# Value products written to all four partition quadrants by PE, in place of loads that replicate the values

### What does this kernel compute?

```python
# x: (4, 512, 128); 16 heads of 8; hidden 512
def ffn(x):     # ternary weights
    h = layer_norm(x, ln1_g, ln1_b)
    h = gelu(h @ ternary(w1).T + b1)
    h = layer_norm(h, ln2_g, ln2_b)
    return h @ ternary(w2).T + b2

def attention(x):
    q, k, val = heads(x @ Wq + bq), heads(x @ Wk + bk), heads(x @ Wv + bv)
    pos = heads_of(sinusoid(512, 128) @ Wp + bp)
    score = ((q + u) @ k.T + relative_shift((q + v) @ pos.T)) / sqrt(8)
    out = softmax(score) @ val
    return merge(out) @ Wo + bo

x = x + 0.5 * ffn(layer_norm(x))
x = x + attention(layer_norm(x))
x = x + 0.5 * ffn(layer_norm(x))
```

### Which lines change?

PE computes each block of 32 tokens four times, each time into another 32 partitions of PSUM: a group is 128 tokens, 16 products of a 32-column stationary operand with the 128 columns of Wv. There are 16 groups, two of them at each of three steps in the feed-forward part and ten at its last steps. ScalarE copies the even groups from PSUM to `v_rep`, the vector engine the odd ones. The sixteen loads and the bias additions are gone. One product gives bv @ Wo, and the vector engine adds it to the row of bo. GpSimd spreads head 0 as well.

```diff
+V_GROUPS = 4 * B
+V_EARLY = 6
...
+        def v_bank(n):
+            return 2 + n % 2 if n < V_EARLY else 2 + (n - V_EARLY) % 4
+        def v_groups(step):
+            early = [k + 1 for k in QK_STEPS if QK_STEPS[k] < B - 1]
+            if step in early:
+                return range(2 * early.index(step), 2 * early.index(step) + 2)
+            return range(V_EARLY, V_GROUPS) if step - 1 in QK_STEPS else ()
+        def v_tiles(n):
+            return v_rep[:, 4 * n:4 * n + 4, :].rearrange("p a n -> p (a n)")
...
@@ sync
-            sp.wait_ge(ff[0]["x_new"], NT)
-            sp.wait_ge(v_ready, B)
-            vr = v_rep[:, :, :].rearrange("p (t k) n -> p t k n", k=4)
-            for quad in range(4):
-                for kq in range(4):
-                    sp.dma_start(vr[32 * quad:32 * quad + 32, :, kq, :],
-                                 v_sb[32 * kq:32 * kq + 32, :, :]).then_inc(v_rep_in, 16)
             for b in range(B):
                 sp.wait_ge(u_out[b], 32)
                 stage_content(sp, 1, 1, b, staged[1])
@@ gpsimd
-            pool.wait_ge(v_rep_in, 16 * 16)
+            for par in range(2):
+                pool.wait_ge(v_copied[par], V_GROUPS // 2)
+            spread_v(0, 0)
             spread_v(1, 1)
             pool.wait_ge(v_diag_ready, 8)
+            pool.wait_ge(bo_ready, 1)
@@ scalar, in ffn(0)
+                    for m in v_groups(n - 1):
+                        if m % 2 == 0:
+                            act.wait_ge(v_mm, m + 1)
+                            nc.scalar.activation(v_tiles(m), ps[v_bank(m)], ACT.Copy).then_inc(v_copied[0], 1)
@@ scalar, between the exponentials of head 0
-                    if h == 0 and 7 <= q < 11:
-                        quad = q - 7
-                        rows32 = slice(32 * quad, 32 * quad + 32)
-                        act.wait_ge(v_diag_zero, 2)
-                        act.wait_ge(v_rep_in, 16 * 16)
-                        nc.scalar.activation(v_diag[rows32, 0, :, quad, :], v_rep[rows32, :, 0:HP],
-                                             ACT.Copy).then_inc(v_diag_ready, 1)
@@ vector, in ffn(0)
-                    if n - 2 in QK_STEPS:
-                        v_bias(QK_STEPS[n - 2])
+                    for m in v_groups(n - 1):
+                        if m % 2:
+                            dve.wait_ge(v_mm, m + 1)
+                            nc.vector.tensor_copy(v_tiles(m), ps[v_bank(m)]).then_inc(v_copied[1], 1)
@@ vector, after ffn(0)
+            dve.wait_ge(bv_mm, 1)
+            dve.wait_ge(rows_in, 16)
+            nc.vector.tensor_tensor(bo_row, bo_row, ps[6][:, 0:D], ALU.add).then_inc(bo_ready, 1)
...
-                if n == 0 and isinstance(h, int) and h == 1:
-                    dve.wait_ge(v_rep_in, 16 * 16)
@@ tensor
-                    if n - 1 in QK_STEPS:
-                        v_product(QK_STEPS[n - 1])
+                    for m in v_groups(n):
+                        v_product(m)
...
-            def v_product(b):
-                if b:
-                    pe.wait_ge(v_ready, b)
-                else:
+            def v_product(m):
+                b, t = divmod(m, 4)
+                if m == 0:
                     pe.wait_ge(ff[0]["x_new"], 3 * 4)
-                for t in range(4):
-                    c = slice(b * S + t * 128, b * S + (t + 1) * 128)
-                    ins = mm(ps[2][:, t * 128:(t + 1) * 128], xT[:, c], wv_sb, start=True, stop=True)
+                elif m == V_EARLY:
+                    pe.wait_ge(ff[0]["x_new"], NT)
+                if m in (V_EARLY + 2, V_EARLY + 3):
+                    pe.wait_ge(q_split, 2 * 3)
+                    pe.wait_ge(k_split, 3)
+                elif m >= V_EARLY + 4:
+                    pe.wait_ge(v_copied[m % 2], m // 2 - 1)
+                elif m >= 2:
+                    pe.wait_ge(v_copied[m % 2], m // 2)
+                for kq in range(4):
+                    tokens = xT[:, b * S + 128 * t + 32 * kq:b * S + 128 * t + 32 * kq + 32]
+                    for j in range(4):
+                        ins = mm(ps[v_bank(m)][32 * j:32 * j + 32, kq * D:(kq + 1) * D], tokens, wv_sb,
+                                 start=True, stop=True, skip_group_check=True)
                 ins.then_inc(v_mm, 1)
...
             ffn(0)
-            pe.wait_ge(v_ready, B)
+            pe.wait_ge(wo_in, 16)
+            pe.wait_ge(vectors_in, 16)
+            mm(ps[6][:, 0:D], rep_ap(bvc, [(0, D)]), wo_sb[:, :], start=True, stop=True).then_inc(bv_mm, 1)
+            for par in range(2):
+                pe.wait_ge(v_copied[par], V_GROUPS // 2)
+            pe.wait_ge(bo_ready, 1)
```

More of the change, by code:

```diff
@@ L81, in macaron_kernel @@
         half_const = sb("half_const", [128, D])
-        rows = sb("rows", [128, 3, D])
+        rows = sb("rows", [128, 2, D])
         wo_sb = sb("wo_sb", [128, D])
-        vectors = sb("vectors", [128, 19])
+        vectors = sb("vectors", [128, 20])
         cols = sb("cols", [128, 32])
@@ L122, in macaron_kernel @@
         zs = pTf[:, 10240:12288].bitcast(F16).rearrange("p (a n) -> p a n", a=4)
-        v_sb = pTf[:, 12288:14336].rearrange("p (t n) -> p t n", t=NT)
         w1_sb = pTf[:, 14336:14848].rearrange("p (c n) -> p c n", c=HC)
@@ L139, in macaron_kernel @@
         g2c, lb2c, b1c = (vectors[:, n:n + HC] for n in (7, 11, 15))
-        b2_row, bo_row, bv_row = (rows[:, n, :] for n in range(3))
+        bvc = vectors[:, 19:20]
+        b2_row, bo_row = (rows[:, n, :] for n in range(2))
         quc, qvc = cols[:, 0:1], cols[:, 1:2]
@@ L196, in macaron_kernel @@
         k_split_last = sem("k_split_last")
-        v_ready = sem("v_ready")
-        v_rep_in = sem("v_rep_in")
+        v_copied = [sem("v_copied_even"), sem("v_copied_odd")]
+        bv_mm = sem("bv_mm")
+        bo_ready = sem("bo_ready")
         z_out = sem("z_out")
@@ L535, in _ @@
             act.dma_start(rows[:, :, :].rearrange("p a n -> p (a n)"),
-                          bass.AP(rows_d.tensor, rows_d.offset, [[0, 128], [1, 3 * D]])).then_inc(rows_in, 16)
+                          bass.AP(rows_d.tensor, rows_d.offset, [[0, 128], [1, 2 * D]])).then_inc(rows_in, 16)
             def ln_evac(f, g):
@@ L1195 @@
     vectors = [at[n].reshape(-1) for n in ("ffn_ln1_g", "ffn_ln1_b", "attn_bq", "attn_u", "attn_v", "attn_bk",
-                                           "attn_bp", "ffn_ln2_g", "ffn_ln2_b", "ffn_b1")]
+                                           "attn_bp", "ffn_ln2_g", "ffn_ln2_b", "ffn_b1", "attn_bv")]
     laid_out = [
@@ L1203 @@
         ("vectors", np.concatenate(vectors).reshape(-1, 128).T),
-        ("rows", np.concatenate([at["ffn_b2"], at["attn_bo"], at["attn_bv"]])),
+        ("rows", np.concatenate([at["ffn_b2"], at["attn_bo"]])),
         ("wqkv", np.concatenate([at["attn_Wq"], at["attn_Wk"], at["attn_Wv"]], axis=1)),
```

### What did one profiled run look like?

The page is one execution under the profiler, slowest core; times in us unless marked ns, Lnnn a source line. Parts: engine busy times, 40 slices in busy tenths (PEclk is TensorE's granted clock), DMA queues, the critical chain, the costliest instruction groups (busy, mean ns, idle before and its releaser), DMA issues.

```text
span 456.3 us, 17086 instructions
## 1 busy us (share of the span) xinstructions
PE 345.6 (76%) x6846; PEld 276.0 (60%) x6846; DVE 394.7 (87%) x574; ACT 262.2 (57%) x646; POOL 110.7 (24%) x153
## 2 busy tenths in 40 slices
PE   1878875091698798898988988989889879666784
PEld 1656653070387577676766776767767767663564
DVE  8787985072699999999999999999999999938685
ACT  2667435040766666666666666666666666513980
POOL 6536553300412202012022021020220220024652
PEclk9998987587599999999999999999999999977998
DMA  7005159799313223132132131321321401300002
GB/s 214 1 1 201 31 188 339 198 185 164 85 27 81 52 62 79 27 83 67 25 84 63 37 80 31 73 74 18 92 61 30 86 7 35 65 17 1 1 24 70
DMA packets 68627, 34.88 MB, mean 76 GB/s; under 512 B 37136, under 2 KB 67376, under 8 KB 68464
## 3 DMA queue, kind: packets, MB, share of 16 engines
q1 hardware_dynamic: 67824, 33.42, 30.9%
q10 hardware_dynamic: 576, 0.80, 0.7%
q0 software_dynamic: 192, 0.18, 0.1%
HBM read 19.17 MB, written 11.01 MB: 66 GB/s over the span
## 4 chain that ended last, share of the span: by engine, by line
DVE 55%; issue 17%; PE 8%; SPq 7%; ACT 6%; POOL 2%; DMA 2%; DVEq 1%; POOLq 0%; ACTq 0%
DVE pT L886 28%; DVE negmax L876 17%; SPq L353 4%; DMA v_rep<-pT 2%; PE pair L1006 2%; DVE xh L692 2%; ACT v_rep L588 2%; DVE sqsum L804 1%; ACT v_rep L576 1%; PE pair L1159 1%; DVE v_rep L810 1%; PE pair L961 1%; DVE stat L682 1%; DVE x L818 1%; SPq L291 1%
## 5 line engine op out<-in xcount | busy, mean ns | idle before, releaser
L615 ACT ACTIVATE probs<-pair,negmax 128x512 f32<-128x512 f32 x256 | 173.7, 683 | 117.4 <-DVE negmax L876 117.3
L1092 PE MATMUL pair<-stage_k,stage_c 128*32 128x512 f16 x1024 | 117.6, 408 | 67.4 <-ACT probs L615 51.3
L886 DVE STREAM_TRANSPOSE pT<-probs 128x1024 f32<-128x1024 f32 x128 | 157.1, 1227 | 12.5 <-ACT probs L615 12.5
L876 DVE TENSOR_REDUCE negmax<-pair 128x2 f32<-128x1024 f32 x128 | 152.1, 1188 | 17.5 <-PE pair L1109 17.5
L1098 PE MATMUL pair<-stage_z,stage_q 128*32 128x512 f16 x1024 | 112.1, 386 | 0.0
L1092 PEld LDWEIGHTS pair<-stage_k,stage_c 128*32 128x32 f16 x1024 | 50.7, 140 | 90.0 <-ACT probs L615 66.9
L1109 PE MATMUL pair<-stage_z,stage_q 128*32 128x438 f16 (+58 forms) x1024 | 103.4, 282 | 0.0
L1104 PE MATMUL pair<-stage_z,stage_q 128*32 128x16 f16 (+56 forms) x1024 | 98.6, 278 | 0.0
L497 POOL COPY v_diag<-v_rep 32x512 f32 (+1 forms) x60 | 36.4, 607 | 249.3 <-PE pair L1124 208.2
L1124 PE MATMUL pair<-pT,v_diag 128*32 128x128 f32 (+1 forms) x2176 | 92.5, 268 | 3.6 <-DVE pT L886 3.6
L1124 PEld LDWEIGHTS pair<-pT,v_diag 128*32 128x32 f32 x2176 | 72.5, 112 | 4.1 <-DVE pT L886 3.8
(11 more groups left out here) (109 smaller groups left out, 298.1 us busy)
## 6 DMA issues: line engine op xcount, KB each, us to landing
v_rep<-pT SPq DMA_DIRECT2D x16, 256.0 KB, 7.2
stage_z<-z_scratch SPq DMA_DIRECT2D x16, 254.0 KB
qs_scratch<-pT SPq DMA_DIRECT2D x12, 256.0 KB, 2.7
stage_q<-qs_scratch SPq DMA_DIRECT2D x126, 24.0 KB
stage_z<-z_scratch SPq DMA_DIRECT2D x16, 128.0 KB
qc_scratch<-pT SPq DMA_DIRECT2D x8, 256.0 KB, 3.0
kc_scratch<-pT SPq DMA_DIRECT2D x8, 256.0 KB, 3.3
stage_k<-kc_scratch SPq DMA_DIRECT2D x16, 128.0 KB
```

Of the source, the lines that this page charges most:

```text
L615: nc.scalar.activation(probs[:, q % 6, :], score_pair(q // 2)[:, q % 2, :], ACT.Exp, bias=negmax[:, q % 8:q % 8 + 1], accum_out=rowsum[:, ...
L876: nc.vector.tensor_reduce(negmax[:, 2 * n % 8:2 * n % 8 + 2], score_pair(n)[:, :, :], AX.X, ALU.max, negate=True).then_inc(max_ready, 1)
L886: nc.vector.transpose(pT[:, par, 2 * n:2 * n + 2, :].rearrange("p a s -> p (a s)"), probs[:, 2 * n % 6:2 * n % 6 + 2, :].rearrange("p a s ...
L1092: mm(bank[32 * j:32 * j + 32, :], all_rows[:, 32 * j:32 * j + 32], stage_k[:, par, :], start=True, stop=False, skip_group_check=True)
```

### How fast was the old version?

| what | value |
|---|---|
| median of the runs | 457.0 us |
| profiled execution: its time / span | 458.05 / 456.3 us |
| PE busy (matmul) | 345.6 us, 76% |
| VectorE (DVE) busy | 394.7 us, 87% |
| ScalarE (ACT) busy | 262.2 us, 57% |
| GpSimd (POOL) busy | 110.7 us, 24% |
| value loads (`v_rep<-pT`, `v_sb` lies in the space of `pT`) | 16 of 256 KB, 7.2 us median to landing |

### What was expected?

The prediction took the kernel, in this stretch, to be bound by what feeds the vector engine. It summed 457.0 - 12.4 (value loads) + 2.2 (added PE products) = 446.8 us, range 443.6 to 450.2.

### Did it help?

The edit saved 2.4% of the run time.

| | before | after |
|---|---|---|
| median of 4 runs each | 456.69 us (456.35 to 458.02) | 445.73 us (445.51 to 447.46) |
| ratio | | 0.9763, 95% interval 0.9731 to 0.9795 |
| profiled execution: its time / span | 458.05 / 456.3 us | 447.46 / 445.3 us |
| PE / VectorE busy | 345.6 / 394.7 us | 357.0 / 398.2 us |
| ScalarE / GpSimd busy | 262.2 / 110.7 us | 263.9 / 113.4 us |

The kernel is 11.0 us faster by the medians. The prediction was 446.8 us, range 443.6 to 450.2.

What follows compares the result with a forecast made beforehand.

Steps and rivals of the forecast that it cites:

- The stall that was named: Head 0, ScalarE waiting 11.71 us for the value loads: the loads were said to cost 12.4 us on the path.
- the late loads of head 1: SyncE's order: with the value loads gone, issued some 20 us earlier, so they should not become the next wait.
- The step that was mis-sized: Added PE work ahead of attention: three early pairs, each 1.0 to 1.7 us more, 2.2 us added in the sum.
- The tail: Ten groups after the feed-forward part: 10 to 14 us from about 74, fitting narrowly before the first score product at 91.07.
- The strongest way to be slower: PE's quadrant products run one after another: 4.2 us a group, tail ending near 117, kernel about 474 us; chance of slower 0.03.

### Why was the prediction right?

**Main cause.** In the kernel before, sixteen DMA loads that replicate the values stood in the way twice: ScalarE stopped 11.71 us for them between the exponentials of head 0, and in SyncE's order they stood ahead of the loads of head 1, whose queries were issued only from 111.34 us on. The change removes both. From head 0's first row maximum on VectorE to head 1's first ("the head interval") it took 29.87 us before and 18.51 after, 11.36 us less, and the medians fell by 11.0 us, from 456.69 to 445.73.

**The stall that was named is right, but it is two waits, not one.** The prediction read 12.4 us from the pace of the row maxima: one every 2.26 us, so that head 1's first was due at 111.5 and not at 123.92. It put that time to ScalarE's wait and treated the late loads of head 1 as something that should not become the next wait. They were one already, hidden under the first. With ScalarE's wait alone taken out of the kernel before, the head interval fell by 2.75 us only, PE waited 12.15 us for the queries of head 1, and the kernel was 0.65% faster in place of 2.4%. With the loads of head 1 moved to ScalarE's queue, ahead of attention, and the value loads left in place, ScalarE still waited 12.00 us and the kernel was 0.9% slower. With the loads of head 1 held back in the new kernel until head 0's sixth maximum, and no value loads, it lost 6.53 us of the interval and 1.5% of its time. So neither wait's own length is its price: the gains in the interval of removing one and the other are 2.75 and -0.89 us, and that of removing both 11.36. This is shown by the runs. The -0.89 holds a cost of its own: the values arrived later, 21.42 us behind head 0's first maximum against 20.53.

**Why moving the loads to another queue did not help.** Issued from ScalarE's queue, the loads of head 1 were out by 95.74, but the sixteen value loads then took SyncE 22.84 us to issue, where they had taken 20.05 us (86.79 to 106.84), and the wait for the values ended 30.17 us after their first issue instead of 27.79 (116.64 and 114.58 in the two timelines). The loads of one queue slowed those of the other. The Trainium skill says why ("Trainium Kernel Development and Optimization", Key Constraints): loads issued from several engines run on the same DMA engines and only the issuing time is saved. This trace agrees, with those numbers.

**The step that was mis-sized: the products.** The prediction added 2.2 us for PE work on the path (1.0 to 1.7 us more for each of three early pairs of groups, and a tail of ten groups, 10 to 14 us, that fits "narrowly"). A pair took 1.96 us at a granted clock of 1.00, 64 records, where four products of before took 1.05 us at the same clock: 0.9 us more. But PE had slack there: the writes of the first queries of batches 0, 1 and 2 kept their distances to 0.01 us (8.24 and 5.85 us before, 8.25 and 5.85 after). The tail took 10.8 us, from 75.83 to 86.6, and ended 7 us ahead of the first score product, which waits for its keys. With 112 products in place of 256 the ratio to the kernel before was 0.9767 against 0.9763. Only where the clock was low did a pair show: in the run with the loads of head 1 held back the first pair took 3.22 us, at a granted clock of 0.58, and the next query write came 0.6 us later.

What the change cost in the whole stretch ahead of attention is about as small as executions differ. From a copy of ScalarE that lies ahead of all value products (at 47.41 before, 49.44 after) to head 0's first maximum it took 46.64 us before and 47.17 after, 0.53 more; with fewer products it took 46.85, and 46.28 in the kernel before with ScalarE's wait taken out. Two parts of it move against each other. From the write of batch 2's first queries to the issue of head 0's keys it took 14.25 us before, 15.13 after and 15.38 with fewer products, so the products are not what lengthens it; the cause stays open. From there to the first score product it took 5.00 us before and 3.80 after: 4.62 to 6.50 in the three kernels with the value loads behind the keys, and 3.62 to 4.07 in the three without.

**The strongest way to be slower did not come.** It was that products in different quadrants run one after another, 4.2 us a group, for a kernel of about 474 us (its own terms, 446.8 and 26 us more for the tail, give 473). They overlap: 64 records in 1.96 us are 31 ns each, 8 records in 1.05 us of the plain products are 131 ns each, a factor of 4.3. "TensorE: Matmul & The Clock Gate" of the Trainium skill (Part 3, row/col tiling) describes such tiles as running at the same time; this trace agrees, for fp32 operands with 128 moving columns.

**Two errors that cancel.** The pace promised 12.4 us and the interval gave 11.36: after the change the second maximum of head 0 came 0.66 us later behind the first (2.16 us, against 1.50), and head 1 begins with 0.43 us of waiting for PE. The second maximum waits for PE's score products in both kernels, and PE began them at a granted clock of 0.50, the lower of its two levels (1.2 GHz): from 93.6 to 97.6 after, behind 6.58 us of idle time, and from 91 to 94 before, behind 16.12. Of the 2.2 us for the products, the stretch ahead of attention shows 0.53. Their sum, -12.4 + 2.2 = -10.2, lies 0.8 us from the measured -11.0. That it is so close is in part luck: the terms were off by 1.0 and 1.7 us, in opposite directions.

**What the profiled pair shows besides is for the most part not the change.** In the profiled execution of the new kernel head 0 began 2.56 us later and the part behind the interval was 2.20 us shorter. By 49 us, before any value product, this execution was already 2.03 us behind (the copy at 49.44, before at 47.41). From 30 to 35 us PE ran there at the lower level of its clock; in the 5 us ahead of that the two executions had been alike (PE busy for 2.83 us at 1.00 before, 3.04 us at 0.99 after). The views by stretch, kernel before and then after (stretch and its length, PE, weight loads, VectorE, ScalarE, GpSimd busy, granted clock, DMA share, GB/s):

```profile
30.00:35.00 5.00, 4.49 (x42) 4.05 (x43) 4.86 (x17) 2.81 (x5) 0.00 (x0) 1.00 0.11 37
```

```profile
30.00:35.00 5.00, 4.28 (x25) 3.85 (x26) 4.86 (x16) 1.31 (x3) 0.00 (x0) 0.50 0.06 20
```

Two further executions with the same program up to that point (the new kernel with the loads of head 1 held back, and with fewer products) show 1.00 in this stretch and their first query write at 57.84 and 58.02, like the 57.73 of before and unlike 60.61. The profiled run was also the slowest of the four of its kernel (447.46; the others 445.51 to 445.79). At the end it is the other way round: 32 records of a transpose took 5.75 us before, at a clock of 0.52 in that stretch, and 3.84 us after, at 0.93. The part from head 1's first maximum to the end, 332.38 us before and 330.18 after, took 330.67 and 332.12 us in the two variants of the kernel before and 332.75 and 331.74 in those of the new kernel, so it differs between executions and not with the change.

### What carries over to other kernels?

When one transfer is waited for by an engine in the middle of its work, look in the queue that issues it for what stands behind it: a second wait may lie under the first, and, as here (2.75 and -0.89 us alone, 11.36 together), removing one may pay little until both are gone. Price a change by the interval between two marks of the pacing engine, before and after, and not by the length of the wait that the trace names. Here the value products kept PE busy for 15.4 us (three pairs of 1.96 us and 9.52 in the tail) where the plain ones had taken 4.84, and the kernel still gained, because PE had that time to spare while others waited for loads and the DMA replication was on the path.

### What did the hardware show that I had not expected?

- Sixteen loads of 256 KB from SBUF to SBUF took 20.05 us to issue, about 1.25 us each, while the seven loads just ahead of them took 0.6 to 0.7 us each; beside thirteen other loads from a second queue the sixteen took 22.84 us.
- Fp32 products in four quadrants cost PE about a quarter of the time a record that plain products cost: 31 ns against 131. A group of 128 tokens has sixteen of them in place of one plain product, and took 0.98 us in place of 0.26.
- The stretches in which PE has half its clock differ between executions of the same program: 30 to 35 us showed 0.50 in one and 1.00 in two others. In the one, the first query write came 2.6 to 2.8 us later and head 0's first maximum 1.6 to 2.1 us later than in the others, about as much as the term of the products that was predicted. That the clock made this delay is argued from the stretch where it arose, and no run tests it.
